# Attention over histories: the order of exp and the keys' copy on ScalarE

## The edit

In the second half of a loop's pass, ACT does exp and the copy of the carried least value ahead of the copy of the transposed keys, where before it did them behind it. The half that begins a group keeps its order.

```diff
-            def step(k, i, g):
+            def step(k, i, g, scored=None):
                 base(k, i, g)
                 hold(k, i)
+                if scored is not None:
+                    exp(scored)
                 turn(k, i)
@@
                     relu0(0, i)
-                    step(1, i, g)
-                    exp(i - 1)
+                    step(1, i, g, i - 1)
                     relu1(0, i)
```

## What the kernel has to compute

```python
keys = tag_table[hist_tags] + artist_table[hist_artists]
...
att_in = jnp.concatenate([qx, keys, qx - keys, qx * keys], axis=-1)
h = prelu(jnp.einsum('bti,oi->bto', att_in, att_w0) + att_b0, att_a0)
h = prelu(jnp.einsum('bti,oi->bto', h, att_w1) + att_b1, att_a1)
score = ... # one linear layer with att_w2, att_b2 over h
mask = jnp.arange(T)[None, :] < seq_lengths[:, None]
score = jnp.where(mask, score, -1000000000.0)
att = jax.nn.softmax(score, axis=1)
hist_att = jnp.einsum('bt,bte->be', att, keys)
feat = jnp.concatenate([user_emb, q, target_artist_emb, hist_att], axis=1)
z = prelu(feat @ mlp_w0.T + mlp_b0, mlp_a0)
z = prelu(z @ mlp_w1.T + mlp_b1, mlp_a1)
z = (z @ mlp_w2.T + mlp_b2)[:, 0]
return jax.nn.sigmoid(z)
```

## Baseline

| | before |
|---|---|
| median of 3 runs | 1582.91 us (1580.89 to 1585.1) |
| the profiled execution's own time | 1586.25 us |
| its span | 1584.2 us |
| mean granted clock of TensorE | 0.615 |
| busy share: PE, DVE, POOL, ACT | 73%, 72%, 58%, 49% |
| chain that ended last: PE, DVE, issue, POOL | 22%, 20%, 17%, 13% |
| gathers (L542): mean of one, idle put down to issue | 966 ns, 258.5 us over 832 |
| exp of two passes that follow each other in a loop | start at 734.10 and 744.63 us |

### Its profile

How to read it: one execution, slowest core, us unless ns; L and a number is a source line. 1 busy time by engine, 2 the same in 40 slices (tenths; PEclk the granted TensorE clock), 3 DMA queues, 4 the chain that set the end, 5 groups by cost and what they waited for, 6 DMA issues and landing times.

```text
span 1584.2 us, 23820 instructions
## 1 busy us (share of the span) xinstructions
PE 1155.5 (73%) x3593; PEld 563.5 (36%) x3594; DVE 1134.1 (72%) x3489; ACT 776.4 (49%) x2086; POOL 919.7 (58%) x966
## 2 busy tenths in 40 slices
PE   0014888778878878878878879888677977877775
PEld 0002433334434434434433434344333433433333
DVE  3807888777767777767777777677777777767765
ACT  2403555445545545545545545545454545445442
POOL 7534666657747737756757647657474647446420
PEclk9999655555555655555556655555665556556565
DMA  7871111411211111111111101102011101011110
GB/s 269 228 287 23 24 24 22 32 18 26 28 22 25 27 20 24 26 28 22 25 27 25 32 15 25 31 17 34 14 30 23 31 14 35 15 26 31 24 20 1
DMA packets 83746, 66.15 MB, mean 42 GB/s; under 512 B 60118, under 2 KB 66902, under 8 KB 82966
## 3 DMA queue, kind: packets, MB, share of 16 engines
q0 software_dynamic: 31232, 35.52, 12.6%
q1 hardware_dynamic: 51730, 24.05, 5.9%
q10 hardware_dynamic: 772, 6.47, 1.0%
HBM read 53.82 MB, written 18.04 MB: 45 GB/s over the span
## 4 chain that ended last, share of the span: by engine, by line
PE 22%; DVE 20%; issue 17%; POOL 13%; DMA 8%; DVEq 7%; ACT 4%; SPq 2%; POOLq 0%; ACTq 0%
POOL got L542 12%; PE p L771 8%; PE p_t L765 7%; DMA got<-bank,stage 5%; PE p L778 5%; DVE part L1186 4%; DVE keys L1138 3%; DVE keys L1144 2%; ACT keys_t L619 2%; DVEq L349 2%; DMA stage<-slot_rows 2%; PE p_s L788 1%; DVE held L1193 1%; DVE top L1112 1%; ACT neg L643 1%
## 5 line engine op out<-in xcount | busy, mean ns | idle before, releaser
L542 POOL DMA_INDIRECT got<-bank,stage x832 | 803.9, 966 | 539.9 <-issue 258.5
L771 PE MATMUL p<-keys_t,w_keys 128*81 128x512 f32 x480 | 460.5, 1061 | 4.0 <-ACT keys_t L619 1.8
L765 PE MATMUL p_t<-ident,keys 128*128 128x128 f32 x960 | 247.7, 408 | 175.3 <-DVE keys L1144 174.6
L1156 DVE SCALAR_TENSOR_TENSOR hid<-neg,coslopes,p 81x512 f32<-81x512 f32 x480 | 292.0, 608 | 104.0 <-ACT neg L643 55.8
L788 PEld LDWEIGHTS p_s<-w,hid 128*128 128x128 f32 x960 | 215.3, 293 | 321.1 <-issue 320.3
L778 PE MATMUL p<-hid,w 81*64 81x256 f32 x960 | 253.7, 626 | 7.5 <-DVE hid L1156 7.3
L765 PEld LDWEIGHTS p_t<-ident,keys 128*128 128x128 f32 x960 | 176.8, 222 | 194.1 <-DVE keys L1144 193.9
L643 ACT ACTIVATE neg<-p 81x512 f32<-81x512 f32 x240 | 141.7, 591 | 171.9 <-PE p L771 171.7
L788 PE MATMUL p_s<-w,hid 128*128 128x2 f32 x960 | 198.2, 311 | 31.1 <-DVE hid L1156 31.0
L619 ACT ACTIVATE keys_t<-p_t 128x512 f32<-128x512 f32 x240 | 143.1, 596 | 83.6 <-PE p_t L765 80.1
L614 ACT ACTIVATE held<-keys 128x256 f32 (+1 forms) x240 | 98.7, 411 | 157.2 <-DVE keys L1144 157.0
(11 more groups left out here) (165 smaller groups left out, 923.4 us busy)
## 6 DMA issues: line engine op xcount, KB each, us to landing
got<-bank,stage POOLq DMA_INDIRECT x832
bank<-main SPq DMA_DIRECT2D x2, 3104.0 KB
group_row<-sorted_rows SPq DMA_DIRECT2D x17, 204.0 KB
stage<-slot_rows SPq DMA_DIRECT2D x208, 2.0 KB
row_sb<-hist SPq DMA_DIRECT2D x4, 800.0 KB, 27.4
bank<-tag_table SPq DMA_DIRECT2D x1, 3125.0 KB
bank<-artist_table SPq DMA_DIRECT2D x1, 3125.0 KB
main<-tag_table ACTq DMA_DIRECT2D x1, 3104.0 KB
```

Source lines behind the costliest of these rows:

```text
L542: pool.indirect_dma_start(out=tile[k][:, t, :], out_offset=None, in_=bank, in_offset=bass.IndirectOffsetOnAxis(ap=by[k][:, t:t + 1].bitcas ...
L765: mm = pe.transpose(p_t[k][:, t * P:(t + 1) * P], keys[k][:, t, :], ident[:, :])
L771: pe.matmul(p_0[k][0:X0, :], w_keys[:, :], keys_t[k][:, :], start=False, stop=True, skip_group_check=True).then_inc(s_l0[k], 1)
L1156: dve.scalar_tensor_tensor(hid, neg, coslope, x, ALU.mult, ALU.add).then_inc(done, 1)
```

## Timing with the edit

Faster: a run takes 1.3% less time than it did.

The changed kernel took 1564.41 us (median of 4 runs, 1559.56 to 1566.3), the kernel before 1583.07 us beside it (4 runs, 1580.89 to 1585.1). The ratio is 0.9873, with a 95% interval of 0.9857 to 0.989: 18.7 us faster. The profiled executions' spans are 1584.2 us before and 1563.1 us after, 21.1 us apart.

What follows compares the result with a forecast made beforehand. One ring was taken to bound nearly every loop pass: VectorE waits for ACT's exp, TensorE for keys. 91 to 95 passes at 0.28 us give 26 us, less one or two: 1559 us, range 1550 to 1575.

Steps and rivals of the forecast that it cites:

- the ring: In nearly every loop pass VectorE waits for ACT's exp, 94.2 us over 120 passes, and TensorE 0.98 us for keys.
- The size of the shift: On ACT in loop passes, exp begins 0.3 us earlier, about 0.15 us being needed to see the least value.
- The price of the late copy: Keys' copy on ACT begins 0.78 us later, its TensorE matmul some 0.55 us; about 0.1 us of idle is left.
- the sum: Over the loop passes: 91 to 95 passes at 0.28 us, 26 us, less one or two for tight ends: 1559 us.
- The rival that was named: TensorE's late matmul reaches the next transposes after the keys; pass grows 0.2 us, about 1602 us; slower given 0.06.
- The first group's passes: In the first group, extra VectorE work stands between least value and weights; no gain was counted there.
- GpSimd's eight gathers: On GpSimd in each pass, eight gathers take 10.2 of 10.53 us, near the limit of the new 10.26 us pass.

Runs made afterwards that it cites:

- the filled runs: Spare matmuls that nobody reads at each loop pass's end on TensorE: three in the kernel before, 1578.01 us; two in the changed kernel, 1562.44 us.

## Afterwards

### Why the prediction was right, and where its sum was off

The main cause of the 18.7 us: in every loop pass outside the first group the ring of exp, weighing, next keys, TensorE's layers and next scores waited for exp, and exp waited for ACT's copy of the transposed keys. With exp ahead of that copy, the time from the least value to exp's start fell from 0.48 to 0.03 us on the mean of 75 passes, and a pass that ran at 1.2 GHz throughout from 10.54 to 10.14 us in the median. With the new order kept and exp alone held back to 0.50 us behind the least value, the kernel took 1594.67 us: the gain was gone.

- The forecast was faster, 1559 us and between 1550 and 1575; 1564.41 us was measured. What bounds the loop (VectorE waits for exp, TensorE for the keys) was read rightly.
- The size of the shift was put too low: 0.28 us a pass, with 0.15 us for ACT to see the least value. The forecast names no row for this figure; in the kernel before ACT was nearly always busy when the value came (it waited for it 3 times in 120 passes). ACT starts exp 0.03 us behind it, and the shift is 0.42 us.
- The price of the late copy was put too high. TensorE's layer 0 was to start 0.55 us later and leave TensorE 0.1 us of slack ahead of the next transposes. Against the least value it starts 0.29 us later: exp is 0.12 us sooner than forecast, and ACT starts the keys' copy 0.11 us after the one-column copy ahead of it began, not 0.24 us. And in the timelines only 0.02 of these 0.29 us reach the end of TensorE's work ahead of the next transposes (3.79 us behind the least value before, 3.81 after): its last layer waits less for VectorE now (13.8 us in all, 31.0 before). So 0.62 us of waiting for keys are left. With the keys' copy another 0.2 us later the kernel took 1565.06 us, and with it 0.24 us earlier 1561.73 us.
- The step that failed is one that the sum left out: it took TensorE's clock as given. Exp's waits behind the least value shrank by 39.1 us from the 17th pass to the 119th, and the time by 21.3 us. In the 75 passes inside groups exp's earlier start gave 33.6 us and the rest of the pass took 17.0 us of it again; 12.3 of these lie in the stretch of TensorE's transposes and layers. Passes without any time at 2.4 GHz gained the full 0.40 us; those with some took 10.27 us in the old order, 0.36 us less than the others, and 10.22 us in the new one, no less than the others. That accounts for some 14 us. The profile before has 195 us at 2.4 GHz after the first 200 us and a second profile of the same kernel 201 us; four profiles of the new order have 89 to 126 us. In the old order 23 of 75 passes had that stretch under 4.1 us, in the new one 5.
- So two errors of opposite sign nearly cancelled: the shift was too small by a third, and the part lost to the clock was missing. That the time came out 5 us from the likeliest value is partly luck.
- That the clock can carry such amounts is shown from the other side: with three matmuls that nobody reads in TensorE's wait, the old order had 399 us at 2.4 GHz and took 1578.01 us, 5 us less than without them (ratio 0.9966), though at 1.2 GHz they made a pass 0.30 us longer.
- The rival that was named, TensorE too late for the next transposes, did not come: in the timeline it still waits 0.62 us for them. The first group's passes gave nothing, as forecast (11.64 us before, 11.71 us after on the mean, extra VectorE work being between least value and weights). GpSimd's eight gathers did not stop the pass at 10.2 us, but they come close: when two spare matmuls raised the new order's clock, the wait for landed rows doubled to 97.8 us and the time hardly moved (1562.44 us).

What stays open: why the new order gets less time at 2.4 GHz, and less of it where TensorE is on the path. The shorter pass alone does not explain it, since with exp held back and passes of 10.6 us the new order had 109 us. TensorE's new wait ahead of the layer may be part of it: with the carried value behind the keys' copy, which nearly removes that wait, the one profile has 113 us, but the clock's mean over its four executions is 0.597, between the 0.584 of the changed kernel and the 0.607 of the kernel before, and too scattered (0.568 to 0.627) to say. How much the time at 2.4 GHz gives also differs between profiles: in that run the 20 passes with some of it took 9.95 us on the mean and the other 55 took 10.31 us, while in the changed kernel's profile both kinds took 10.22 us. No run held the clock equal in both orders; the share of the clock rests on the comparison of passes with and without time at 2.4 GHz, in one profile of the changed kernel and two of the kernel before (the second has 29 passes without such time, 10.54 us in the median, and 46 others, 10.30 us on the mean).

### What to carry to other kernels

When an engine serves two others in program order, find which of its results closes the ring, and put that one first; the price of the delayed one is read from the idle time of the engine that gets it. Take the latency from a row in which the consumer was already waiting, not from one in which it was busy. For a loop in which TensorE goes between 1.2 and 2.4 GHz, keep some of the gain back in the sum: count the passes that already run short in the profile, and judge the change by the passes at 1.2 GHz alone before the whole time.

### What the runs showed of the hardware

- Work that nobody reads made the kernel faster. Three 128x128 matmuls a pass raised the granted clock's mean from 0.57 and 0.58 to 0.66 and 0.64 (from 300 to 840 and from 840 to 1500 us), and took 5 us off the time, although a pass without any time at 2.4 GHz became 0.30 us longer by them. The Trainium skill, page "TensorE: Matmul & The Clock Gate", section "What's actually happening", says that the default state is throttled and that activity releases the throttle; the filled runs agree. By that sentence alone one would expect the changed kernel, with the same work in less time, to get more of the high clock; it got less, and here the measurement decides.
- Time at 2.4 GHz was worth more where more of it fell on the path: of 130 us in the 75 passes of the old order 30 fell into TensorE's stretch, and passes with some of it were 0.36 us shorter; of 80 us in the changed kernel's 12 did, and such passes were no shorter on the mean.
- ACT starts a short instruction before the one ahead has ended: the 512-column copy started 0.11 us after a one-column copy of 0.20 us.
